# A 16-head attention kernel: its feed-forward part as jobs among the last tiles, its layer norm by blocks of 512 tokens

### What is the reference?

```python
# x: 1 x 2048 x 256; 16 heads of 128; ffn: 256 -> 256, 8 experts of rank 16
def attn(x, W_K, W_Q, W_V, W_O):
    k = einsum('ihd,bpd->biph', W_K, x); q = einsum('ihd,bpd->biph', W_Q, x)
    v = einsum('ihd,bpd->biph', W_V, x)
    scores = einsum('biph,biqh->biqp', k, q)
    mask = tril(ones((pos, pos)))
    masked = scores * mask - 1e10 * (1.0 - mask)
    attn = softmax(masked / sqrt(128.), axis=-1)
    z = einsum('biqp,biph->biqh', attn, v)
    return einsum('df,bqf->bqd', W_O, z.transpose(0, 2, 1, 3).reshape(b, pos, -1))

def ffn(x, W_base, b_base, router_W, A, Bw):
    base_out = einsum('bsd,od->bso', x, W_base) + b_base
    expert = argmax(softmax(einsum('bsd,ed->bse', x, router_W)), axis=-1)
    h = einsum('bsd,erd->bser', x, A) * one_hot(expert, 8)[..., None]
    return base_out + einsum('bser,eor->bso', h, Bw) * 2.0

xn = layernorm(x)                      # no weight, eps 1e-5
out = x + attn(xn, ...) * silu(ffn(xn, ...))
```

### Which lines change?

Start: moments, inverse deviation and scaling are made block by block (jobs m and n), with the scaling of blocks 1 to 3 on GpSimd; only what the string START lists stands ahead of the first tile, and the first pair has a string of its own, FIRST. The accumulator is no longer cleared: the first head's output writes it. End: the last pair has the string LAST, in which the feed-forward part stands as jobs of the aux ring, by halves of a block: routing matmuls L, transposition T, base and LoRA matmuls G, silu Y, and final product and sum F. The bias is added by VectorE where it reads the bank of G, and no longer by matmuls. The finals of blocks 0 and 1 run on GpSimd, those of 2 and 3 on VectorE, each half is stored by itself, and x is fetched again into buffers that have come free. The masked row maxima write their elementwise result over their own PSUM bank.

```diff
+START = (
+    "m0 n0 m1 n1 N00 N10 m2 Pq00 n2 Pk00 N01 N11 M0010 M0000 M0020 M0030 Pq01 Pk01 M0110 N02 m3 n3 M0111 M0120 "
+    "V01 M0100 M0130 M0101 M0131 "
+)
...
+FIRST = (
+    "M0121 N12 V00 | Pq02 Pk02 M0220 | v M0201 M0212 v M0221 N03 M0202 N13 | | M0210 M0200 Pq03 | M0230 Pk03 v "
+    "M0211 M0302 v | M0222 V20 M0232 V11 | M0231 V10 M0331 v | M0321 Z0 M0303 v V21 S0 v | O00 M0323 M0312 v v "
+    "M0310 | M0332 M0300 | O01 M0313 | v M0311 | M0322 v v | M0301 M0330 | v M0333 | v S1 Z1 Pq11 M0320 | v O10 | "
+    "Pk11 v v | Pk10 | Pq10 v | v v | v | v | O11 M1010 | v v M1020 | V31 | M1110 v | v | v M1100 | M1000 v | v "
+    "M1030 Pq12 M1120 | Z2 M1111 v | v V30 | S2 v | M1131 v M1121 O20 Pk12 | M1130 M1101 v v | M1222 v M1210 "
+    "M1202 v M1232 | M1200 M1211 | O21 Pq13 M1230 v | M1212 v M1322 | S3 M1220 v | M1310 v M1221 v Z3 | M1201 | "
+    "O30 O31 v | M1312 M1231 v | v M1301 S4 Z4 M1300 M1331 | Pk13 M1330 | M1321 v Pk21 | v | M1323 M1333 v | v "
+    "O40 v | O41 | M1302 v | v M1303 v M1313 | M1332 | Pq20 v v M1320 M1311 | Pq21 | v Z5 v | Pk20 | v | v | v S5 "
+    "| v M2000 Pq22 v M2101 | O50 | v M2230 O51 | M2131 v | v M2221 | v | v v M2020 Z6 | M2120 M2010 | v v M2210 "
+    "M2111 | M2030 | v M2211 v | M2121 | M2100 v M2220 v | S6 M2201 v | O60 M2231 O61 v | | M2130 M2110 v M2200 "
+)
...
+LAST = (
+    "w V10 Pk02 V00 w M0202 Pk03 V01 w z7 | s7 | Pq03 | o70 M0222 v | v o71 M0311 | v M0212 S0 | M0232 v M0313 "
+    "M0321 | v V11 M0333 V21 v Z0 | M0320 v M0332 | M0330 M0301 | O00 v v M0302 M0303 | v O01 M0322 | v M0300 | "
+    "M0331 v M0310 Pk10 Pq11 | | v V20 v | M0323 M1120 | v M0312 v M1130 Pk11 | | S1 v Pq10 | M1131 v | M1010 Z1 "
+    "M1020 v | v v O10 | V31 v | | v M1000 O11 v | v v M1110 | M1121 M1030 S2 | Z2 M1100 v | V30 M1111 v Pq12 "
+    "M1101 O20 v M1221 | M1220 M1200 | M1231 v M1230 | M1210 | O21 v v | v | v | Pk12 | M1201 v v | M1212 M1211 | "
+    "v | v M1222 | v Pq13 M1202 | v S3 v Z3 M1232 L00 v O30 | O31 | S4 M1330 | v L01 | v Pk13 v | M1321 M1322 | "
+    "M1331 v M1300 | v M1310 T0 | M1312 v M1333 Z4 | v L10 v G00 M1301 O40 | M1303 O41 M1332 | S5 L11 v | v M1313 "
+    "v M1302 | | G01 v | v M1320 M1323 T1 Z5 v M1311 | v | G10 | v v v | | O50 v | v O51 | v | G11 v | L20 v | "
+    "L21 v | v | T2 Z6 L30 | v S6 | Y0 Y1 G20 v | v L31 | F00 v | G21 v v | | v | v | v | T3 O60 v O61 | w w w Y2 "
+    "z7 F21 F01 F20 s7 G30 G31 o70 Y3 o71 F10 F11 F30 F31 "
+)
...
-    kinds.insert(kinds.index((Sums, (groups * PAIRS - 1,))), (Base, (0,)))
...
+    follow(START, 0)
     for n, step in enumerate(steps):
         kinds.append((Score, (n, *step)))
-        follow(listed[n % tiles], n // tiles)
-    follow(AFTER_LAST, PAIRS)
+        i = n // tiles
+        follow((first if i == 0 else final if i == PAIRS - 1 else listed)[n % tiles], i)
+    follow(final[tiles], PAIRS)
...
+        def gate(b):
+
+            return (gates[:, 0], token_rows(wraw[:, 0:2, :]), gates[:, 1], token_rows(spread[:, :, :]))[b]
+
+        def gated_rows(b):
+
+            return gate(b) if b < 2 else ps[:, 2 * (b - 2):2 * (b - 1), :].rearrange("p a (t d) -> p (a t) d", d=D)
+
+        def x_copy(b):
+
+            return token_rows((maxrow[:, 0:2, :], probs[:, 0:2, :], maxrow[:, 2:4, :], probs[:, 2:4, :])[b])
...
+                if isinstance(job, Final):
+                    sp.wait_ge(result[job.b], job.half + 1)
+                    t = TB * job.b + 2 * job.half
+                    sp.dma_start(out_t[job.b][:, 2 * job.half:2 * job.half + 2, :], acc[:, t:t + 2, :])\
+                      .then_inc(stored, 16)
...
+                if at == X_FIRST and last:
+                    sp.wait_ge(seeded, tiles_until(GROUPS * PAIRS - 3))
+                    sp.dma_start(x_copy(0), xt[0]).then_inc(x_again[0], 16)
+                if at == TILES - 1 and last:
+                    sp.wait_ge(seeded, PAIRS * TILES)
+                    sp.dma_start(x_copy(2), xt[2]).then_inc(x_again[2], 16)
+                    sp.wait_ge(lo_ready, PAIRS * TILES)
+                    sp.wait_ge(sum_done, PAIRS * TILES)
+                    for b in (1, 3):
+                        sp.dma_start(x_copy(b), xt[b]).then_inc(x_again[b], 16)
+            sp.wait_ge(stored, 2 * 16 * NB)
...
-            nc.gpsimd.memset(acc[:, :, :], 0.0).then_inc(acc_clear, 1)
-            his = 2
+            his, finals = 2, 0
             for job in plan:
+                if isinstance(job, Scale) and job.b:
+
+                    pool.wait_ge(normed, TB + 4 * (job.b + 1))
+                    for t in range(TB * job.b, TB * (job.b + 1)):
+                        nc.gpsimd.tensor_scalar(acc[:, t, :], acc[:, t, :], moments[:, t, 0:1], rstd[:, 5, t:t + 1],
+                                                ALU.subtract, ALU.mult).then_inc(scaled, 1)
+                if isinstance(job, Final) and job.b < 2:
+                    t, mine = TB * job.b + 2 * job.half, slice(2 * job.half, 2 * job.half + 2)
+                    finals += 1
+                    pool.wait_ge(gated, silus.index(job.b) + 1)
+                    pool.wait_ge(aux_free, out_aux[job.b, job.half] + 1)
+                    a = acc[:, t:t + 2, :]
+                    nc.gpsimd.tensor_tensor(a, a, gated_rows(job.b)[:, mine, :], ALU.mult).then_inc(attended, 1)
+                    pool.wait_ge(attended, finals)
+                    pool.wait_ge(x_again[job.b], 16)
+                    nc.gpsimd.tensor_tensor(a, a, x_copy(job.b)[:, mine, :], ALU.add).then_inc(result[job.b], 1)
...
+                    for step, raw, w_hi, w_lo in (
+                            (14, wraw[:, 0, 0:FW], flat(wqk_hi[:, 0])[:, 0:FW], flat(wqk_lo[:, 0])[:, 0:FW]),
+                                                        (36, wraw[:, 1, 0:FW], flat(wv_hi[:, :, :])[:, 0:FW], flat(wv_lo[:, :, :])[:, 0:FW]),
+                            (LORA_STEP, wraw[:, 2, 0:D], lora_hi, lora_lo)):
+                        if at == step:
                             split_weights(raw, w_hi, w_lo, ffn_in, 64, his + 1, ffn_w_ready)
                             his += 1
...
-                act.wait_ge(routedT, b + 1)
-                nc.scalar.activation(rT_hi[:, :, :], routed_T(b), ACT.Copy).then_inc(routedT_hi, 1)
-                act.wait_ge(lora_done, b + 1)
-                if b >= 2:
-                    act.wait_ge(attended, b - 1)
-                nc.scalar.activation(gate[:, b % 2, :, :], ffn_banks(b)[:, :, 0:D], ACT.Silu).then_inc(gated, 1)
+                elif isinstance(job, Silu):
+                    act.wait_ge(aux_free, gate_aux[job.b] + 1)
+                    if job.b >= 2:
+                        act.wait_ge(hi_ready, PAIRS * TILES)
+                    if job.b == 3:
+                        act.wait_ge(z_lo_ready, GROUPS * PAIRS - 1)
+                    nc.scalar.activation(gated_rows(job.b), gate(job.b), ACT.Silu).then_inc(gated, 1)
...
+            def block_moments(b):
+
+                tiles = range(TB * b, TB * (b + 1))
                 dve.wait_ge(x_in[b], 16)
-                for t in range(TB * b, TB * (b + 1)):
+                for t in tiles:
                     op = nc.vector.bn_stats(stats[:, t, :], acc[:, t, :])
-            op.then_inc(normed, 1)
-            dve.wait_ge(normed, 1)
-            for t in range(NT):
-                op = nc.vector.bn_aggr(moments[:, t, :], stats[:, t, :])
-            op.then_inc(normed, 1)
-            dve.wait_ge(normed, 2)
-            nc.vector.tensor_scalar(rstd[:, 0, :], moments[:, :, 1], EPS, None, ALU.add).then_inc(moments_done, 1)
-            dve.wait_ge(sqrt_done, 1)
-
-            r, v = rstd[:, 2, :], rstd[:, 0, :]
-            nc.vector.reciprocal(r, rstd[:, 1, :]).then_inc(normed, 1)
-            dve.wait_ge(normed, 3)
-            nc.vector.tensor_tensor(rstd[:, 3, :], r, r, ALU.mult).then_inc(normed, 1)
-            dve.wait_ge(normed, 4)
-            nc.vector.scalar_tensor_tensor(rstd[:, 4, :], rstd[:, 3, :], -0.5, v, ALU.mult, ALU.mult)\
-              .then_inc(normed, 1)
-            dve.wait_ge(normed, 5)
-            nc.vector.scalar_tensor_tensor(rstd[:, 5, :], rstd[:, 4, :], 1.5, r, ALU.add, ALU.mult)\
-              .then_inc(normed, 1)
-            dve.wait_ge(normed, 6)
-            for t in range(NT):
-                nc.vector.tensor_scalar(acc[:, t, :], acc[:, t, :], moments[:, t, 0:1], rstd[:, 5, t:t + 1],
-                                        ALU.subtract, ALU.mult).then_inc(normed, 1)
-            dve.wait_ge(consts, 1)
+                op.then_inc(stats_done, 1)
+                dve.wait_ge(stats_done, 2 * b + 1)
+                for t in tiles:
+                    op = nc.vector.bn_aggr(moments[:, t, :], stats[:, t, :])
+                op.then_inc(stats_done, 1)
+                dve.wait_ge(stats_done, 2 * b + 2)
+                nc.vector.tensor_scalar(rstd[:, 0, TB * b:TB * (b + 1)], moments[:, TB * b:TB * (b + 1), 1], EPS, None,
+                                        ALU.add).then_inc(moments_done, 1)
+
```

(174 more changed lines are left out.)

137 lines of the change are left out of this document (43 added, 94 removed).

### What did one profiled run look like?

One profiled execution on the slowest core, in us unless ns is written; L12 is line 12 of the kernel. 1 busy time (PEld: TensorE's weight loads), 2 busy tenths in 40 slices (PEclk: granted clock), 3 DMA queues, 4 the chain that ended last, 5 costly groups with the idle time before them and its releaser, 6 DMA issues.

```text
span 1421.4 us, 22882 instructions
## 1 busy us (share of the span) xinstructions
PE 1386.3 (98%) x7532; PEld 1169.3 (82%) x7532; DVE 1208.4 (85%) x2605; ACT 1089.7 (77%) x2260; POOL 850.2 (60%) x688
## 2 busy tenths in 40 slices
PE   5899999999999999999999999999999999999996
PEld 4688888888888888888888888888888888888775
DVE  6688998889898988889988898989888899888964
ACT  2578886888778787788868887787877888688851
POOL 3265675557666575666755576665756667555850
PEclk9799999999999999999999999999999999999998
DMA  2110001000100000100010001001011000100002
GB/s 81 31 31 16 14 10 46 8 16 16 31 23 9 23 16 23 30 16 12 13 45 9 16 16 31 24 8 23 14 25 31 16 10 14 36 15 16 16 31 89
DMA packets 30070, 33.73 MB, mean 24 GB/s; under 512 B 11008, under 2 KB 17664, under 8 KB 29952
## 3 DMA queue, kind: packets, MB, share of 16 engines
q1 hardware_dynamic: 29952, 32.26, 9.1%
HBM read 30.02 MB, written 2.23 MB: 23 GB/s over the span
## 4 chain that ended last, share of the span: by engine, by line
PE 94%; DVE 3%; DMA 1%; ACT 1%; issue 1%; SPq 0%; DVEq 0%; ACTq 0%
PE ps L295 27%; PE ps L297 26%; PE ps L296 26%; PE ps L749 9%; PE ps L784 2%; PE ps L761 1%; DVE p_lo L579 1%; PE ps L812 1%; DVE partmax L593 1%; PE ps L702 0%; DMA acc<-x_dram 0%; DVE acc L571 0%; PE ps L718 0%; DVE stats L549 0%; DMA spread<-max_dram 0%
## 5 line engine op out<-in xcount | busy, mean ns | idle before, releaser
L448 POOL TENSOR_TENSOR colsum<-colsum,probs 128x512 f32<-128x512 f32 (+3 forms) x512 | 661.8, 1293 | 207.4 <-ACT probs L526 167.9
L579 DVE TENSOR_TENSOR p_lo<-probs,p_hi 128x512 fp32r<-128x512 f32 (+3 forms) x640 | 537.5, 848 | 13.7 <-ACT p_hi L527 13.6
L526 ACT ACTIVATE probs<-ps 128x512 f32<-128x512 f32 (+3 forms) x640 | 346.1, 541 | 145.1 <-PE ps L297 83.8
L503 ACT ACTIVATE ps<-maxrow 128x512 f32<-128x512 f32 (+3 forms) x640 | 356.2, 557 | 0.0
L527 ACT ACTIVATE p_hi<-ps 128x512 fp32r<-128x512 f32 (+3 forms) x640 | 345.7, 540 | 0.0
L593 DVE TENSOR_REDUCE partmax<-ps 128x1 f32<-128x512 f32 x384 | 256.5, 681 | 3.0 <-PE ps L749 0.3
L295 PE MATMUL ps<-p_hi,v_hi 128*128 128x512 f32 (+3 forms) x640 | 239.4, 374 | 1.4 <-DVE p_lo L579 0.9
L295 PE MATMUL ps<-qT_hi,kT_hi 128*128 128x512 f32 (+3 forms) x640 | 236.3, 369 | 3.6 <-ACT ps L503 3.6
L749 PE MATMUL ps<-kT_hi,qT_hi 128*128 128x512 f32 (+3 forms) x640 | 233.9, 388 | 1.7 <-DVE qT_lo L587 1.0
L297 PE MATMUL ps<-p_hi,v_lo 128*128 128x512 f32 (+3 forms) x640 | 233.2, 364 | 0.0
L296 PE MATMUL ps<-qT_lo,kT_hi 128*128 128x512 f32 (+3 forms) x640 | 233.0, 364 | 0.0
(11 more groups left out here) (108 smaller groups left out, 2232.7 us busy)
## 6 DMA issues: line engine op xcount, KB each, us to landing
spread<-max_dram SPq DMA_DIRECT2D x64, 256.0 KB, 3.8
wraw<-wqk_dram SPq DMA_DIRECT2D x16, 256.0 KB, 4.2
acc<-x_dram SPq DMA_DIRECT2D x4, 512.0 KB, 6.8
wraw<-wv_dram SPq DMA_DIRECT2D x8, 256.0 KB, 4.8
wraw<-wo_dram SPq DMA_DIRECT2D x8, 256.0 KB, 3.3
probs<-x_dram SPq DMA_DIRECT2D x4, 512.0 KB, 4.5
out_dram<-acc SPq DMA_DIRECT2D x4, 512.0 KB, 2.9
max_dram<-rowmax SPq DMA_DIRECT2D x64, 2.0 KB, 1.4
```

The costliest lines, as they stand in the source:

```text
L448: nc.gpsimd.tensor_tensor(total[:, c0:], total[:, c0:], tile[:, c0:], ALU.add)\
L503: nc.scalar.activation(st[job.n % SCORE_BANKS][:, c0:], maxrow[:, job.g, c0:], ACT.Copy)\
L526: nc.scalar.activation(probs[:, k, c0:], src, ACT.Exp, scale=SCALE).then_inc(probs_ready, 1)
L579: nc.vector.tensor_tensor(p_lo[:, k, c0:], probs[:, k, c0:], f32(p_hi[:, k, c0:]), ALU.subtract)\
```

### How long did it take before?

| | |
|---|---|
| time, median of 3 | 1423.0 us |
| profiled execution: time / span | 1423.18 us / 1421.4 us |
| TensorE matmul busy | 1386.3 us (98%) |
| VectorE busy | 1208.4 us (85%) |
| ScalarE busy | 1089.7 us (77%) |
| GpSimd busy | 850.2 us (60%) |
| mean granted TensorE clock | 0.99 |
| share of the last chain on TensorE | 94% |

### Faster or slower?

Run time went down by 1.2%.

The changed kernel takes 1405.88 us (median of 4 runs, 1404.64 to 1406.64), the kernel before 1422.96; the ratio is 0.988 with a 95% interval of 0.9862 to 0.9897, so it is 17.1 us faster. Its profiled execution has a span of 1404.1 us.

What follows compares the result with a forecast made beforehand. TensorE was taken to bound the middle, leaving gains only from removed work and from idle time and low clock at the ends. Sum: 1423.0 - 6.5 (end) - 9.5 (start) = 1407 us, range 1399 to 1415.

Steps and rivals of the forecast that it cites:

- its two parts: Ends of the kernel: about -6.5 us at the end and about -9.5 us at the start.
- What bounds the kernel: Middle: TensorE busy 679.84 of 680 us, so work moved into the ring lengthens it nearly one for one.
- The main cause: End, from 1370 us: -6.7 for bias matmuls, -2.7 idle time, +3 for split and waits, about -6.5 us.
- The bias matmuls: End: 0.42 us for each of 16 token tiles, 6.7 us, vanish into an addition on VectorE.
- The split: Last half pair: 392-column matmuls become 256 and 136 columns, 2 us more, plus 1 us for waits on VectorE.
- Idle time: End: 17 us remain behind the last tile, TensorE working about 7, so its idle time falls from 12.7 to 10.
- The start: Start, with block 0 alone ahead: about 9.5 us less, part of it from the clock.
- The prediction put the first score at about 33 us: Start: with block 0 alone ahead, first score near 33 us instead of 48.74.
- Its other terms: Start: about 6 us of skipped transposes, projections and maxima return inside the ring; about 15 us of idle is unavoidable.
- The way to the other side: Last head: added VectorE work delays value matmuls, sums queue behind x copies; over 16 us, 1425 us; slower 0.03.

### Why the prediction's total was right and its two parts were not

The forecast was 1407 us (1399 to 1415) and the time is 1405.88. That the total came out is luck: it promised 3.9 us too much at the start and 5.5 us too little at the end, and the two errors nearly cancel.

**What bounds the kernel: right.** The claim was that TensorE fills the middle, so that time can only come from work that disappears and from idle time and low clock at the ends. From the second pair to the start of the last, the kernel took 995.7 us before and 996.0 after.

**The main cause: less for TensorE to do and to wait for at the end, 12.0 of the 17 us.** The claim was 6.5 us. The largest part is the 32 one-row matmuls that added the bias, 8.2 to 8.5 us of TensorE time. With the old start put back, the changed kernel took 1411.28 us, so the end alone is worth 11.6; compared at the same tiles, the two traces give 12.0. From the last pair on, TensorE was idle for 14.1 us before and 9.2 after (4.8 less), and busy for 196.1 and 189.0 (7.2 less). Of the 7.2, about 1.5 is half of the 2.9 us that it worked at 1.2 GHz in the old tail; in the new tail it did nothing at the low clock. The remaining 5.7 are the bias matmuls less what the split of the feed-forward matmuls costs.

- *The bias matmuls were mis-sized: 8.2 to 8.5 us of TensorE time, not 6.7.* The prediction took the 0.42 us of each pair of one-row matmuls and not the late starts around them (the full matmuls ahead and behind take 0.27 and 0.28 us from start to start, where their neighbour takes 0.18). Taken out of the kernel before, TensorE worked 8.2 us less, 0.51 per pair; put back into the changed one, it worked 8.5 us more, 0.53 per pair. The Trainium skill, TensorEngine Tiling (Array Packing), Key Properties, says that changing the tiling mode drains TensorE. The late starts on both sides of the one-row matmuls would fit that, but no run here shows that they change the mode, nor tells a drain from other costs of such a matmul.
- *Their removal alone is worth less than their time.* Taken out of the kernel before and nothing else changed, they gave only 4.8 us (1418.05 us). The wait of the LoRA matmuls for VectorE grew from 2.3 to 5.0, which takes 2.7 of the 8.2; the other 0.7 goes with a start that came 1.1 us later in that profile. Put back into the changed kernel, whose TensorE is full there, they cost 8.7 us (1414.53), part of the spread of those runs being the clock (7.4 to 8.7 at the changed kernel's clock of 0.997).
- *The split: about right.* The prediction gave 3 us for the narrower matmuls, 256 and 136 columns instead of 392, and for new waits in the last half pair. By difference the split costs 8.2 to 8.5 less 5.7, 2.5 to 2.8 us. Counted from start to start it is somewhat more: the 96 matmuls of 392 columns take 18.6 us with no one-row matmuls among them, the 192 that replace them 22.0. The new waits are 0.4 us.
- *Idle time was mis-sized: 4.8 us less, not 2.7.* The stretch from the last tile on is 17.9 us long, where 17 was said, but TensorE works 10.4 us in it instead of about 7, since one block's base and LoRA matmuls are still there. So 7.5 us of idle time are left there, not 10.
- *The clock was left out at the end.* In the change it gave the 1.5 us above. The same feed-forward jobs put behind the last tile brought the time to 1424.56 us, all that the change had gained. Idle time was 9.0 us more, and TensorE twice fell to 1.2 GHz, for 10.2 us of work, which costs 5.1; another 4.5 us I can't name. That kernel, too, has the stores by halves and the finals of two blocks on GpSimd, so they do not shorten the idle time by themselves. With the jobs among the tiles the clock stayed at 2.4 GHz until 1402.95 us, when TensorE had nothing left to do. The place alone does not secure that: with the jobs there and the one-row matmuls put back, the clock fell at 1398.1 us with 12.1 us of work left, and the mean clock of those runs went from 0.991 to 1.000.

**The start: right in kind, 5.6 us and not 9.5.** With the old start put back the kernel took 5.4 us more. The prediction put the first score at about 33 us; it came at 36.3. Its other terms held: 15.0 us of idle time ahead of the first exponential (15 was said), and work that comes back among the tiles (4.8 us, 6 was said). Missing were 2.2 us of new idle time behind the first tile. The fall of the clock became shorter, 6.8 us instead of 17, but stayed. The first score's 3.3 us are not explained by any run. The clock's part is: while VectorE worked on the moments of block 3, TensorE sat idle for 1.8 of 4 us, and then ran at 1.2 GHz from 34.2 to 41.0 us. With those moments made 12 us earlier, the fall did not happen and the kernel took 1403.47 us, 2.4 less, although the first exponential gained only 1.0. The low pace also shows in the first projections, in a stretch whose granted clock the profile gives as 1.00: they start every 0.43 us until 20.5 us and every 0.23 us after, and in the kernel before the change of pace comes at 27.3 us. The Trainium skill, TensorE: Matmul & The Clock Gate, Part 1, gives the start-to-start time of a cold matmul of 512 columns as 426.7 ns. The trace agrees for these projections.

**The way to the other side did not come.** It was that gate and routing steps on VectorE hold up the value matmuls of the last head, and that the sums queue behind late copies of x. TensorE had 1.8 us of idle time in the whole last pair, 1.4 before. GpSimd's part of the scaling was no loss either: on VectorE it took a third of the time per instruction (409 ns against 1220), and the kernel took 1407.64 us, 1.8 more by the medians.

### What carries over to other kernels?

Price a matmul by the distance between starts, with that of its neighbours, and not by its own duration: 32 small matmuls with one row cost a fifth to a quarter more than their own time. Where TensorE fills a stretch, work put there costs its full time, and what is gained is the idle time and low clock of the place it came from; where engines wait for each other in turn, part of what is taken out returns as a wait (8.3 us out, 2.7 back). And sum the parts separately: cut both traces at the same tiles, since a right total can hide two wrong terms.

### What did the runs show of the hardware that was not expected?

- A matmul of 256 columns with one row takes 0.20 to 0.23 us from start to start, a full one of 256 columns 0.12, and between full ones of 392 columns the pair starts 0.1 us late, as does the successor of the full one behind it.
- TensorE's first projections ran at the pace of 1.2 GHz (0.43 us from start to start for 512 columns, as the first scores at 36.3 us, where the granted clock is 0.50) in a stretch for which the profile gives a granted clock of 1.00. So a granted clock of 1.00 at the very start is not enough to price a matmul there.
- An idle time of 1.8 us in 4 was followed by a stretch of 6.8 us at 1.2 GHz; with 0.7 us in the same 4 the clock stayed up. In another profile with the same start, 1.7 us of idle time in those 4 were followed by 3.4 us at 1.2 GHz, so the same code does not always lose the same. With the one-row matmuls put back, the clock was at 1.2 GHz from 1398.1 us to the end, while TensorE still had 12.1 us of work; without them it fell at 1402.95, behind the last matmul.
